# One 512-column recurrence per pair of states instead of two of 256, with the factors in four PSUM banks and the graph product made per 256 nodes

### What does this kernel compute?

```python
x = x + matmul(adj, matmul(layernorm(x), weight)) + bias        # adj 8192 x 8192
h = layernorm(x) @ W_fc1.T + b_fc1
u, z = split(h @ W_in.T)                                         # 1024 channels each
u = silu(conv4(u))
dt, B, C = split(u @ W_xproj.T)                                  # 32, 16, 16
delta = softplus(dt @ W_dt.T + b_dt); A = -exp(A_log)            # A: 1024 x 16
for t in nodes:                                                  # per channel and state
    state = exp(delta[t] * A) * state + delta[t] * u[t] * B[t]
    y[t] = sum_over_states(state * C[t])
y = (y + u * D) * silu(z)
out = x + (y @ W_out.T) @ W_fc2.T + b_fc2
```

### Which lines change?

The two scans of a slot become one scan of 512 columns over the whole bank, with the start value 0.0. So that the second state does not run on from the first, the factor in the first column of each state is made zero: after softplus, GpSimd writes 1e30 into column 0 of `delta`, and exp(-1e30*|A|) is 0 (A is kept at or below -1e-27). What the carried state would have given in column 0 is put into `bx` by GpSimd: `ex0` = exp(A*delta[0]) is made by ScalarE (one 16-column instruction a tile), multiplied by `state`, and added to column 0 of `bx`. GpSimd makes `bx` for two pairs in one 1024-column instruction (`ITEM` = 2). The factors get four PSUM banks (`EX_RING` 4, ScalarE three slots ahead where it was two). The fourth bank comes from the graph product: it is now made per chunk of 256 nodes in one bank, two feature halves side by side, so it has twice the products at 256 columns, the support matrix is read once per chunk instead of once per sup, and the stage ahead of the first slot makes 256 nodes of it.

```diff
-EX_RING = 3
-BX_RING = 8
-EX_AHEAD = 2
-BX_AHEAD = 4
+EX_RING = 4
+SG = 1
+MULT_LAG = 2 - SG
+BIG = 1e30
+A_LEAST = 1e-27
+ITEM = 2
+BX_RING = 4
+EX_AHEAD = 3
+BX_AHEAD = 6
...
 # VectorE
-            def unit_scan(s, h, i, a):
-                d, np_ = divmod(i, PAIRS)
-                n = 2 * np_ + a
-                hx = h_bank[ex_bank(h, i)][:, a * T:(a + 1) * T]
-                dve.tensor_tensor_scan(hx, hx,
-                                       bx[:, i % BX_RING, a * T:(a + 1) * T], state[:, d, n:n + 1],
-                                       ALU.mult, ALU.add).then_inc(scan_done, 1)
+            def scan(s, h, i):
+                dve.wait_ge(exp_done, count(s, h, SLOTS, i + SG))
+                if i % ITEM == 0:
+                    dve.wait_ge(bx_done, count(s, h, ITEMS, i // ITEM + 1))
+                b, r, o = i % EX_RING, i // ITEM % BX_RING, i % ITEM * 2 * T
+                hs = hx[:, b:b + SG, :].rearrange("p n t -> p (n t)")
+                dve.tensor_tensor_scan(hs, hs, bx[:, r, o:o + SG * 2 * T], 0.0, ALU.mult, ALU.add).then_inc(scan_done, 1)
...
-                    unit_scan(s, h, i, 0)
-                    if i > 0:
-                        unit_mult(s, h, i - 1)
+                    if i % SG == 0:
+                        scan(s, h, i)
+                    in_two_steps(s, h, i, 0, before, following)
+                    n = i - MULT_LAG
+                    if n >= 0:
+                        unit_mult(s, h, n)
                     elif before:
-                        unit_mult(s - 1 + h, 1 - h, SLOTS - 1)
-                    in_two_steps(s, h, i, 0, before, following)
-                    unit_scan(s, h, i, 1)
+                        unit_mult(s - 1 + h, 1 - h, SLOTS + n)
                     in_two_steps(s, h, i, 1, before, following)
...
-                    if i == AT_GREAD and h == 1 and gnn:
-                        read_gnn(s + 1)
+                    if i == AT_GREAD and gnn:
+                        read_gnn(s + h, 1 - h)
...
 # GpSimd
+            def start_tile(s, h, d):
+                pool.wait_ge(first_done, count(s, h, E, d + 1))
+                if not (isinstance(s, int) and s == 0 and h == 0):
+                    pool.wait_ge(st_done, count(s, h, SLOTS, (d + 1) * PAIRS - SLOTS))
+                pool.tensor_tensor(ex0[:, d, :], ex0[:, d, :], state[:, d, :], ALU.mult).then_inc(e0_done, 1)
+            def product(s, h, j):
+                ...
+                    pool.wait_ge(scan_done, count(s, h, SLOTS // SG, (j - BX_RING + 1) * ITEM // SG))
+                v = du[:, d, :].unsqueeze(1).to_broadcast([P, 2 * ITEM, T])
+                pool.tensor_tensor(bx[:, j % BX_RING, :].rearrange("p (a t) -> p a t", t=T), v,
+                                   bc[:, 0, ITEM * q:ITEM * q + ITEM, :].rearrange("p n (a t) -> p (n a) t", t=T),
+                                   ALU.mult).then_inc(bx_raw, 1)
+            def carry_in(s, h, j):
+                ...
+                head = bx[:, j % BX_RING, :].rearrange("p (a t) -> p a t", t=T)[:, :, 0]
+                pool.tensor_tensor(head, head, ex0[:, d, 2 * ITEM * q:2 * ITEM * (q + 1)], ALU.add).then_inc(bx_done, 1)
...
+                if step == 6:
+                    pool.wait_ge(sp_pool, at + 2)
+                    pool.wait_ge(first_done, count(s, h, E, 2 * g + 2))
+                    pool.tensor_tensor(delta[:, 2 * g:2 * g + 2, 0], big[:, :], one[:, :].to_broadcast([P, 2]),
+                                       ALU.mult).then_inc(sp_pool, 1)
...
 # ScalarE
+            def first_exps(s, h, g):
+                act.wait_ge(sp_pool, count(s, h, 3 * E // 2, 3 * g + 1))
+                for d in (2 * g, 2 * g + 1):
+                    ...
+                    act.activation(ex0[:, d, :], a_neg[:, d * NS:(d + 1) * NS], ACT.Exp,
+                                   scale=delta[:, d, 0:1]).then_inc(first_done, 1)
...
-                    act.wait_ge(st_done, count(s, h, SLOTS, ex_before(h, i) + 1))
+                    act.wait_ge(st_done, count(s, h, SLOTS, i - EX_RING + 1))
...
 # TensorE
-                    ins = pe.matmul(g_bank[f][:, :],
+                    ins = pe.matmul(g_bank[:, f * T:(f + 1) * T],
                                     sup_sb[:, r % RING, kt % KL * F + f * P:kt % KL * F + (f + 1) * P],
-                                    adj_sb[:, r % RING, kt % KL * SUP:(kt % KL + 1) * SUP],
-                                    start=(kt == 0), stop=(kt == n_ld * KL - 1))
+                                    adj_sb[:, r % RING, kt % KL * T:(kt % KL + 1) * T],
+                                    start=(m == 0), stop=(kt == n_ld * KL - 1), skip_group_check=True)
...
-            gnn(0, 0, n_mm)
+            gnn(0, 0, 0, n_mm)
```

More of the change, by code:

```diff
@@ L36 @@
 T = 256
-SUP = 2 * T
 KG = 4
@@ L118, in sums_at @@
     return [d * PAIRS + n for d, n in found]
[L121 to L130, removed]
 def dt_group(g):
@@ L138, in tensor_work @@
 def tensor_work(i):
[L140 to L145, removed]
+    w = 0.44 * len(sums_at(i)) + 0.25 * (i % PAIRS == AT_BACK)
+    w += 1.72 * (AT_OUT <= i < AT_OUT + 4)
+    w += 0.86 * (i in (AT_MEAN, AT_VAR))
+    w += 1.72 * (i in range(AT_U, AT_U + E, 2)) + 1.72 * (i in range(AT_Z, AT_Z + E, 2))
+    w += 0.86 * (AT_XP <= i < AT_XP + 4) + 0.86 * (i in range(AT_DT, AT_DT + 3 * (E // 2 - 1), 3) or i == AT_DT_LAST)
+    w += 0.44 * (i >= AT_BC or i < BC_OVER)
     return w
 def vector_work(i):
[L151 to L155, removed]
+    w = 1.85
+    w += 0.8 * (i % PAIRS == AT_GATE) + 0.6 * (i == AT_STORE) + 0.8 * (i == AT_GREAD)
+    w += 0.6 * (i in (AT_MEAN + 1, AT_XN))
+    w += 2.1 * (AT_TAPS <= i < AT_TAPS + E - 2 or AT_SILU <= i < AT_SILU + 2)
+    w += 1.2 * (i - 3 in range(AT_DT, AT_DT + 3 * (E // 2 - 1), 3) or i - 3 - LAST_SLACK == AT_DT_LAST)
     return w
 def gnn_schedule(n_mm):
-    window = [*range(AT_G, SLOTS), *range(SLOTS), *range(AT_GEND)]
-    level = (sum(map(tensor_work, window)) + 2 * n_mm) / sum(map(vector_work, window))
+    window = [*range(AT_G, SLOTS), *range(AT_GEND)]
+    level = (sum(map(tensor_work, window)) + 0.43 * n_mm) / sum(map(vector_work, window))
     done, total, target, ends = 0, 0.0, 0.0, []
@@ L168, in gnn_schedule @@
         target += level * vector_work(i)
-        while done < n_mm and total + 1 <= target:
-            done, total = done + 1, total + 2
+        while done < n_mm and total + 0.21 <= target:
+            done, total = done + 1, total + 0.43
         ends.append(done)
@@ L249, in graph_mamba_program @@
         xtok = [delta[:, 4 * t:4 * t + 4, :] for t in range(2)]
-        xnt = [u[:, t, :, :].rearrange("p e t -> p (e t)")[:, 0:FH * SUP].rearrange("p (f t) -> p f t", f=FH)
+        xnt = [u[:, t, :, :].rearrange("p e t -> p (e t)")[:, 0:FH * KG * P].rearrange("p (f t) -> p f t", f=FH)
                for t in range(2)]
         sout = [y2[:, 4 * t:4 * t + 4, :] for t in range(2)]
-        g_bank = [bank("g0"), bank("g1")]
-        h_bank = [bank("h0"), bank("h1"), bank("h2")]
+        g_bank = bank("g0")
+        hx = ctx.enter_context(nc.psum_tensor("hx", [P, EX_RING, 512], F32))
+        h_bank = [hx[:, n, :] for n in range(EX_RING)]
         y_bank = bank("y0")
@@ L300, in graph_mamba_program @@
         exp_done = sem("exp_done")
+        first_done = sem("first_done")
+        e0_done = sem("e0_done")
+        bx_raw = sem("bx_raw")
         bx_done = sem("bx_done")
@@ L359, in _, with load_adj @@
                 store_s(q, q % 2)
[L361 to L367, removed]
+            def load_adj(s, h, r):
+                first = isinstance(s, int) and s == 0 and h == 0
+                if not (first and r < RING):
+                    sp.wait_ge(adj_used, count(s, h, n_ld, r - RING + 1))
+                sp.dma_start(adj_sb[:, r % RING, :], adj_g[s * 2 + h, r]).then_inc(adj_landed[r % RING], 16)
+                if first and r < RING:
                     for t in range(2):
@@ L381, in store_out, with chunk, iteration @@
                 sp.dma_start(out[s * 2 + h], ob[:, :, :]).then_inc(o_stored, 16)
[L383 to L387, removed]
-                if not first:
[L389 to L396, removed]
-                if begin:
[L398 to L403, removed]
+            def chunk(s, h, first=False, rest=True, begin=True):
+                if rest:
+                    for r in range(ld_first, n_ld):
+                        load_adj(s + h, 1 - h, r)
+                if begin:
+                    for r in range(RING):
+                        load_adj(s + 1, h, r)
+                if not first:
+                    store_out(s - 1 + h, 1 - h)
+                if begin:
+                    load_xin(s + 1, h, True)
+                    for r in range(RING, ld_first):
+                        load_adj(s + 1, h, r)
+            def iteration(s, first=False, begin=True):
+                chunk(s, 0, first=first, begin=begin)
+                chunk(s, 1, rest=begin, begin=begin)
+            load_xin(0, 0, False)
```

(122 more changed lines are left out.)

97 lines of the change are left out of this document (49 added, 48 removed).

### Where does the old version spend its time?

How to read it: one execution, slowest core, us unless ns; L and a number is a source line. 1 busy time by engine, 2 the same in 40 slices (tenths; PEclk the granted TensorE clock), 3 DMA queues, 4 the chain that set the end, 5 groups by cost and what they waited for, 6 DMA issues and landing times.

```text
span 5506.2 us, 78004 instructions
## 1 busy us (share of the span) xinstructions
PE 4401.9 (80%) x18816; PEld 2833.6 (51%) x18816; DVE 5043.1 (92%) x10096; ACT 3202.1 (58%) x6960; POOL 3031.7 (55%) x2409
## 2 busy tenths in 40 slices
PE   8997888788878878887888878887887888787554
PEld 6554455555445555554555554554555555555444
DVE  5059999999999999999999999999999999999999
ACT  2056656566665566666555666556566655666663
POOL 0036555566555556655555655556565555666554
PEclk9999999899989999999999989999998999999777
DMA  5432222222222222222222222222222222221000
GB/s 210 167 130 86 81 77 87 77 88 83 84 78 83 81 77 87 83 81 87 72 80 83 92 78 84 78 77 81 89 87 76 83 86 73 87 83 48 3 1 5
DMA packets 161192, 450.08 MB, mean 82 GB/s; under 512 B 18096, under 2 KB 18352, under 8 KB 160208
## 3 DMA queue, kind: packets, MB, share of 16 engines
q1 hardware_dynamic: 160720, 444.71, 23.7%
HBM read 427.86 MB, written 16.78 MB: 81 GB/s over the span
## 4 chain that ended last, share of the span: by engine, by line
issue 28%; DVE 28%; PE 23%; POOL 16%; ACT 3%; DVEq 1%; POOLq 0%; DMA 0%; ACTq 0%; SPq 0%
POOL bx L449 14%; DVE h L802 12%; PE g L1016 10%; DVE pr L813 10%; PE y L1032 5%; DVE u L865 2%; PE m L1095 2%; PE m L1051 2%; PE m L1132 1%; DVE state L815 1%; ACT h L565 1%; POOL du L476 1%; PE m L1103 1%; PE m L1117 1%; DVE spw L871 1%
## 5 line engine op out<-in xcount | busy, mean ns | idle before, releaser
L449 POOL TENSOR_TENSOR bx<-du,bc 128x512 f32<-128x512 f32 x2048 | 2673.1, 1318 | 1408.9 <-DVE h L802 1187.3
L802 DVE TENSOR_TENSOR_SCAN h<-h,state,bx 128x256 f32<-128x256 f32 x4096 | 2922.2, 739 | 178.5 <-ACT h L565 146.8
L565 ACT ACTIVATE h<-delta,a_neg 128x256 f32<-128x256 f32 x4096 | 1777.3, 468 | 1842.8 <-DVE state L815 1836.3
L1016 PE MATMUL g<-adj_sb,sup_sb 128*128 128x512 f32 x4096 | 2053.3, 640 | 1.7 <-DVE x1n L789 1.7
L813 DVE TENSOR_TENSOR pr<-h,bc 128x512 f32<-128x512 f32 x2048 | 1369.1, 669 | 0.0
L1032 PE MATMUL y<-ident,pr 128*128 128x128 f32 x8192 | 1127.9, 285 | 187.0 <-DVE pr L813 105.5
L1032 PEld LDWEIGHTS y<-ident,pr 128*128 128x128 f32 x8192 | 993.3, 148 | 379.7 <-DVE pr L813 239.9
L1016 PEld LDWEIGHTS g<-adj_sb,sup_sb 128*128 128x128 f32 x4096 | 791.9, 208 | 744.6 <-issue 740.4
L1095 PE MATMUL m<-xc,wc 128*128 128x256 f32 x2048 | 523.9, 401 | 158.4 <-ACT uraw L601 83.7
L1095 PEld LDWEIGHTS m<-xc,wc 128*128 128x128 f32 x2048 | 396.6, 199 | 342.2 <-ACT uraw L601 114.6
L865 DVE SCALAR_TENSOR_TENSOR u<-uraw,cols,u 128x256 f32<-128x256 f32 x768 | 508.0, 713 | 7.6 <-ACT u L607 7.5
(11 more groups left out here) (87 smaller groups left out, 2906.5 us busy)
## 6 DMA issues: line engine op xcount, KB each, us to landing
adj_sb<-adj_g SPq DMA_DIRECT2D x512, 512.0 KB, 3.4
sup_sb<-support SPq DMA_DIRECT2D x512, 256.0 KB, 3.7
delta<-x_tok SPq DMA_DIRECT2D x16, 512.0 KB, 4.0
support<-y SPq DMA_DIRECT2D x16, 512.0 KB, 3.0
xin<-x_fm SPq DMA_DIRECT2D x16, 512.0 KB, 3.5
out<-ob SPq DMA_DIRECT2D x32, 256.0 KB, 2.2
bc<-w_in_t SPq DMA_DIRECT2D x2, 2048.0 KB, 12.3
bx<-w_out SPq DMA_DIRECT2D x2, 1024.0 KB, 9.8
```

The source lines that it names most:

```text
L449: pool.tensor_tensor(bx[:, i % BX_RING, :].rearrange("p (a t) -> p a t", a=2), v, bc[:, 0, np_, :].rearrange("p (a t) -> p a t", a=2), ALU ...
L565: ins = act.activation(h_bank[ex_bank(h, i)][:, a * T:(a + 1) * T], delta[:, d, :], ACT.Exp, scale=a_neg[:, n:n + 1])
L802: dve.tensor_tensor_scan(hx, hx, bx[:, i % BX_RING, a * T:(a + 1) * T], state[:, d, n:n + 1], ALU.mult, ALU.add).then_inc(scan_done, 1)
L1016: ins = pe.matmul(g_bank[f][:, :], sup_sb[:, r % RING, kt % KL * F + f * P:kt % KL * F + (f + 1) * P], adj_sb[:, r % RING, kt % KL * SUP:( ...
```

### How fast was the old version?

| | before |
|---|---|
| median of 3 runs | 5505.69 us (5504.28 to 5510.5) |
| the profiled execution's own time | 5508.13 us |
| its span | 5506.2 us |
| VectorE (DVE) busy | 5043.1 us, 92% |
| TensorE (PE) busy | 4401.9 us, 80% |
| ScalarE (ACT) busy | 3202.1 us, 58% |
| GpSimd (POOL) busy | 3031.7 us, 55% |
| the two scans (L802) busy | 2922.2 us, 4096 instructions |
| HBM traffic | 428 MB read, 17 MB written, 81 GB/s |

### What did the forecast say?

VectorE was taken to bound the kernel, busy 5043 of 5506 us. The sum was 5506 - 240 (scans) - 90 (fourth bank) - 50 (start) + 15 (additions), about 5140 us, range 5040 to 5260.

### Faster or slower?

The edit cost 1.3% of the run time.

The changed kernel takes 5575.44 us (median of 4 runs, 5572.17 to 5577.03) against 5504.98 us for the kernel before in the same series. The ratio is 1.0126, with a 95% interval of 1.011 to 1.0142: it is 1.3% slower, where 5140 us had been forecast.

A forecast was written before the change was run, and what follows sets the result against it.

The forecast's parts named there:

- all columns stay: In VectorE's 2048 slots: the change takes one instruction out of each, while the number of columns stays the same.
- one term for what the change adds: Additions on the path: 32 more graph reads on VectorE, small ScalarE instructions and GpSimd's column sums, about 15 us.
- The saving in the scans: VectorE's scans: one 512-column scan takes 1.18 us where two took 1.30 us; 2048 slots save about 240 us.
- the fixed part (0.12 us): In each VectorE scan: 0.12 us is fixed, beside an estimated 2.1 ns a column.
- The fourth bank's gain: VectorE's 138 us of waits for ScalarE's factors: ScalarE one more slot ahead gives back about 90 us.
- the start: VectorE's 176 us wait for the first graph product: half the columns make it about 50 us shorter.
- The strongest way to end slower: Graph product: doubled weight loads don't hide, TensorE gets some 780 us more and sets the pace; about 5650 us.

### Why was the prediction wrong?

The forecast was 5140 us and a chance of 0.91 of a faster kernel; it came out at 5575 us, slower than the 5505 us of before. In what follows the gate is VectorE's product of y and silu(z), the softplus corrections are its two 512-column instructions at the end of softplus, and `bx` is delta*u*B, which GpSimd makes for the scans. SBUF is the memory that holds most tiles, PSUM the banks that TensorE's results go to.

- **Main cause: VectorE's instructions with two SBUF operands wait out GpSimd's running instruction, and the change made that instruction nearly twice as long and put the gate behind its start.** By VectorE's records, the 256 gates went from 90 to 387 us and the softplus corrections from 183 to 335 us, 448 us more together. With nothing moved but the gate's operand, from SBUF to PSUM (and with it TensorE's wait for the bank), the changed kernel took 5213.5 us, 5.3% less than before. With GpSimd's `bx` instruction cut back from 1024 to 512 columns it took 5214.1 us, and with seven of eight gates moved to where they start ahead of that instruction, 5246.2 us. The Trainium skill says it on the page "SBUF — State Buffer", section "Who interferes with whom": a VectorE instruction with two SBUF inputs contends with a GpSimd instruction that reads SBUF, and issue order decides who waits. The traces agree: 212 of 212 gates that began inside GpSimd's instruction ended 0.28 us after it, while multiplies and scans, which have a PSUM operand, kept their 0.67 and 1.22 us.
- **The step that failed** was that all other instructions keep their time. The sum let the merge take one instruction out of each slot with "all columns stay", and had one term for what the change adds, about 15 us, in which GpSimd's column sums were held cheap because the engine was busy only 55%. GpSimd's longer instruction and the gate's new place were put at nothing; the runs show 448 us there, by which the gates and softplus corrections, held up behind GpSimd, got longer. The busy share says nothing of what one long instruction holds up: it was 57% after, while the instruction went from 1.32 to 2.37 us.
- **That the 448 us is close to the gap of 435 us between forecast and time is luck.** Two other misses nearly cancel: the scans saved 371 us where 240 had been forecast, and VectorE's waits, forecast 90 us shorter, got some 47 us longer.
- **The saving in the scans was under-sized, and for a partly wrong reason.** 240 us had been forecast, as the fixed part (0.12 us) of one scan in each of 2048 slots. The scans' part of VectorE's time fell by 371 us. With the merged scan split in two again (one run, 5635.0 us), 98 us of it went (2335 to 2433 us), which is 48 ns a slot instead of the 120 assumed. The rest is mainly the start value: with only `state` replaced by the constant 0.0 in the kernel before (one run, 5343.6 us), a scan took 679 ns instead of 739, and the scans' part fell by 247 us. The forecast had counted this price within the fixed part of one scan a slot, but the change takes it off both.
- **The fourth bank's gain was lost in other waits.** About 90 us less waiting had been forecast. VectorE's waits before scans did fall, from 170 to 19 us, but its waits before ytmp (y plus the skip term) rose from 11 to 161 us, and 48 us came up before the softplus corrections. At the same slots ScalarE is late in both kernels, behind the silu and its table load; before, the scan waited for its factors, after, ytmp waits for the y that ScalarE passes on to TensorE. That reading is from the traces, no run isolates it, and the cause of the 48 us stays open. The kernel with the gate in PSUM still had 137 us of the wait before ytmp.
- **Right: the start.** 50 us had been forecast for the shorter first graph product; the first scan came 49 us earlier (310.4 for 359.6 us).
- **Right: TensorE's total work isn't the limit.** The strongest way to end slower, weight loads that don't hide and a time of 5650 us, isn't what happened: the time came out near it, but for the other reason. Weight loads grew from 2834 to 3724 us of busy time, and TensorE's busy time for the graph product hardly did. Its products cost 2147 us after for 2053 before, with twice the instructions. With GpSimd's `bx` instruction cut to 16 of each state's 256 columns, TensorE did all its work in a span of 4902 us.

### What carries over to other kernels?

Before you lengthen a GpSimd instruction, or move anything on VectorE, list VectorE's instructions whose two tensor operands both lie in SBUF, and look in the timeline at what GpSimd is doing when each starts. Give them a PSUM operand, put them straight behind the instruction whose end releases GpSimd, or keep GpSimd's instructions short. Such a stall shows as a longer mean of a group and as busy time, not as idle time, so compare means of the same shape (the gate's 414 ns with a PSUM operand against 1590 ns), not shares.

### What did the runs show of the hardware that was not expected?

- A VectorE instruction that GpSimd holds up is recorded as running from its issue: in the kernel after, gates of 256 columns that began inside GpSimd's `bx` instruction ended 0.28 us after it and softplus corrections of 512 columns 0.55 us after it, whatever their start.
- It works the other way too: in the kernel before, 130 `bx` instructions of GpSimd that began 0.16 to 0.18 us into a gate took 1.36 us, against 1.27 where no VectorE instruction with two SBUF operands ran beside them, and the gate kept its 0.40 us.
- A scan whose start value is a column of a tile takes 60 ns longer than one from a constant (739 and 679 ns at 256 columns). One of 512 columns takes 1217 ns and one of 256 takes 676, so 2.1 ns a column.
